# Query products ahead of the turning of x, value loads ahead of turnings, and upper query halves on POOL

**Profiler page.** One profiled execution on the slowest core, in us unless ns is written; L12 is line 12 of the kernel. 1 busy time (PEld: TensorE's weight loads), 2 busy tenths in 40 slices (PEclk: granted clock), 3 DMA queues, 4 the chain that ended last, 5 costly groups with the idle time before them and its releaser, 6 DMA issues.

```text
span 2087.5 us, 29195 instructions
## 1 busy us (share of the span) xinstructions
PE 2044.2 (98%) x11217; PEld 1112.9 (53%) x11217; DVE 1451.8 (70%) x2125; ACT 861.8 (41%) x1070; POOL 139.8 (7%) x104
## 2 busy tenths in 40 slices
PE   8798999999999999999999999999999999999999
PEld 4344444444444444444444444444444478888888
DVE  5785567877787788778877887778785764444443
ACT  4775345455445545544554455445543420000000
POOL 0241000000000000000000000000000101111110
PEclk9999999999999999999999999999999999999999
DMA  8966647656645664565466546654666445555541
GB/s 258 311 222 179 189 106 167 181 140 170 189 131 148 167 183 136 149 169 174 136 156 172 165 136 166 170 156 136 166 168 176 135 101 122 122 134 132 134 121 41
DMA packets 561842, 329.44 MB, mean 158 GB/s; under 512 B 489344, under 2 KB 489344, under 8 KB 557696
## 3 DMA queue, kind: packets, MB, share of 16 engines
q1 hardware_dynamic: 561792, 328.79, 58.4%
HBM read 139.99 MB, written 67.11 MB: 99 GB/s over the span
## 4 chain that ended last, share of the span: by engine, by line
PE 93%; DVE 2%; ACT 2%; DMA 2%; issue 1%; SPq 0%; POOL 0%; ACTq 0%; DVEq 0%
PE ps L857 32%; PE ps L868 31%; PE ps L944 19%; PE ps L921 4%; PE ps L848 3%; PE ps L787 2%; PE ps L707 1%; DMA work_region<-in_L_gnn_value_dram 1%; PE ps L714 1%; ACT work_region L1006 1%; PE ps L814 1%; DVE work_region L1301 0%; DVE stats L1278 0%; DMA work_region<-value_region 0%; ACT value_region L1023 0%
## 5 line engine op out<-in xcount | busy, mean ns | idle before, releaser
L868 PE MATMUL ps<-key_region,work_region 128*128 128x512 f16 x3072 | 670.5, 379 | 2.2 <-DVE work_region L1494 2.2
L857 PE MATMUL ps<-value_region,work_region 128*128 128x512 f16 x3072 | 668.1, 379 | 2.6 <-DMA work_region<-work_region 2.6
L857 PEld LDWEIGHTS ps<-value_region,work_region 128*128 128x128 f16 x3072 | 300.5, 98 | 365.3 <-issue 3.0
L868 PEld LDWEIGHTS ps<-key_region,work_region 128*128 128x128 f16 x3072 | 300.5, 98 | 364.5 <-issue 2.6
L1494 DVE SCALAR_TENSOR_TENSOR work_region<-ps,r_s,work_region 128x512 f32<-128x512 f32 x256 | 190.2, 749 | 153.8 <-PE ps L868 142.8
L1125 ACT ACTIVATE work_region<-work_region 128x1024 f32<-128x1024 f32 x128 | 134.8, 1053 | 349.4 <-DVE work_region L1461 349.4
L1666 DVE SCALAR_TENSOR_TENSOR work_region<-ps,sc,work_region 128x256 f32<-128x256 f32 (+3 forms) x112 | 84.0, 750 | 225.2 <-PE ps L944 225.2
L1467 DVE TENSOR_TENSOR work_region<-work_region 128x1024 f16<-128x1024 f32 x128 | 156.2, 1222 | 77.9 <-ACT work_region L1143 77.9
L944 PE MATMUL ps<-key_region,work_region 128*128 128x256 f16 x1792 | 198.2, 273 | 0.0
L944 PEld LDWEIGHTS ps<-key_region,work_region 128*128 128x128 bf16 x1792 | 175.3, 98 | 20.3
L1131 ACT ACTIVATE work_region<-work_region,nbias,sc 128x1024 f32<-128x1024 f32 x128 | 158.4, 1238 | 51.0 <-DVE nbias L1487 51.0
(11 more groups left out here) (159 smaller groups left out, 1445.2 us busy)
## 6 DMA issues: line engine op xcount, KB each, us to landing
work_region<-in_adj_dram SPq DMA_DIRECT2D x32, 2048.0 KB, 8.5
adj_scr<-work_region SPq DMA_DIRECT2D x128, 256.0 KB, 2.5
work_region<-in_L_gnn_value_dram SPq DMA_DIRECT2D x11, 1024.0 KB, 7.7
work_region<-in_x_dram SPq DMA_DIRECT2D x8, 1024.0 KB, 7.9
value_region<-in_L_gnn_key_dram SPq DMA_DIRECT2D x8, 1024.0 KB, 9.4
q_scr<-work_region SPq DMA_DIRECT2D x8, 1024.0 KB, 5.4
work_region<-q_scr SPq DMA_DIRECT2D x32, 256.0 KB, 8.0
work_region<-in_x_dram SPq DMA_DIRECT2D x32, 256.0 KB, 3.9
```

The costliest lines, as they stand in the source:

```text
L857: last = pe.matmul(bank(6 + b), pT[m][:, lh * (SC // P) + k, :], VV[:, (SC // P) * m + k, rh, :], start=(m == 0 and k == 0 and i == 0), st ...
L868: last = pe.matmul(bank(n % 4), qT[s[1]][:, lh, a, :], KT[:, rh, a, n * D:(n + 1) * D], start=(i == 0), stop=(i == 3 * DB - 1))
```

**Old kernel.**

- median of 3 runs: 2085.33 us (2084.99 to 2088.69)
- profiled execution, its own time: 2089.28 us
- its span: 2087.5 us
- PE, DVE, ACT, POOL busy: 98%, 70%, 41%, 7% of the span
- chain that ended last: PE 93%, DVE 2%, ACT 2%, DMA 2%
- PE busy, 60 to 100 us: 28.1 of 40 us
- PE busy, 200 to 240 us: 28.8 of 40 us
- DMA share, 40 to 100 us: 0.99 to 1.05

**Task.**

```python
h = relu(layernorm(x))
q, k, v = h @ Wq.T + bq, key @ Wk.T + bk, value @ Wv.T + bv
s = (q @ k.T) / 64 * adj
s = where(abs(s) < 1e-5, -1e9, s)
x = x + (softmax(s) @ v) @ Wm.T + bm
h = relu(layernorm(x))
return x + adj @ (h @ weight) + bias
```

**Patch.** PE makes the query products of group k before it turns x of group k+2, where it turned first. The shared maxima of the folded value weight are taken in group 3 instead of 2. POOL converts the query blocks to their upper halves before it subtracts; ScalarE no longer does. ScalarE's squares of the value scan move behind the third query block, and VectorE's scales ahead of its maxima and lower halves. A fifth home for value loads is added, groups 1 and 2 are loaded together, and later loads are issued before the turnings and stores that they stood behind. The split of group 5 moves from tile 1 to tile 0. The exponentials of tile 0 are put between three value evictions.

```diff
-        value_homes = [rows32(r, kb) for r, kb in ((R, 48), (R, 24), (VR, 48), (VR, 56))]
+        value_homes = [rows32(r, kb) for r, kb in ((R, 48), (R, 24), (VR, 48), (VR, 56), (VR, 8))]
...
-        SPLIT_AFTER = {(0, 1): 1, (0, 2): 2, (0, 4): 3, (0, 6): 4, (1, 0): 5, (1, 1): 6, (1, 2): 7}
+        SPLIT_AFTER = {(0, 1): 1, (0, 2): 2, (0, 4): 3, (0, 6): 4, (0, 7): 5, (1, 1): 6, (1, 2): 7}
-        HOME = (0, 1, 1, 1, 2, 3, 2, 3)
+        HOME = (0, 4, 1, 1, 2, 3, 2, 3)
...
+            def home_free(g):
+                sp.wait_ge(split_hi, g + 1)
+                sp.wait_ge(split_lo, g + 1)
...
             sp.wait_ge(q_product, DB * NG)
+            sp.wait_ge(keyT_made, 2 * GT)
             load_values(1)
+            load_values(2)
             store_queries(NG - 1)
...
             turn_values(1)
-            load_values(2)
+            home_free(2)
+            load_values(3)
+            sp.wait_ge(value_product, GT)
+            turn_values(2)
             keep_adj(0, 0)
             keep_adj(0, 1)
-            sp.wait_ge(value_product, GT)
-            turn_values(2)
-            load_values(3)
             keep_adj(0, 2)
...
             load_values(5)
+            home_free(4)
+            load_values(6)
             sp.wait_ge(value_product, 3 * GT)
             turn_values(4)
-            load_values(6)
+            home_free(5)
+            load_values(7)
             keep_adj(1, 0)
             sp.wait_ge(value_product, 4 * GT)
             turn_values(5)
-            load_values(7)
...
-            def lower_queries(k):
+            def split_queries(k):
                 for o in range(DB):
+                    pool.wait_ge(q32_made, DB * k + o + 1)
+                    if o == 0:
+                        wait_from(pool, q_stored[k % 2], 16 * (k // 2))
+                    pool.tensor_copy(qst[k % 2][:, :, 0, o, :], q32[:, o % 2, :].rearrange("p (s n) -> p s n", s=GT)).then_inc(q_hi, 1)
                     pool.wait_ge(q_hi, DB * k + o + 1)
...
-            SHARED_AT = {2: (2, 4, 5), NG - 2: (3, 2, 4)}
+            SHARED_AT = {3: (2, 4, 5), NG - 2: (3, 2, 4)}
...
             for k in range(NG - 1):
+                query_products(k)
                 if k >= 2 and k + 2 < NG:
                     turn_x(k + 2)
-                query_products(k)
...
             def query(k, o):
                 act.wait_ge(q_product, DB * k + o + 1)
                 if o >= 2 or k:
-                    act.wait_ge(q_hi, DB * k + o - 1)
                     act.wait_ge(q_lo, DB * k + o - 1)
...
-                act.wait_ge(q32_made, DB * k + o + 1)
-                if o == 0:
-                    wait_from(act, q_stored[k % 2], 16 * (k // 2))
-                act.copy(qst[k % 2][:, :, 0, o, :], q32[:, o % 2, :].rearrange("p (s n) -> p s n", s=GT)).then_inc(q_hi, 1)
...
-                if DMA_TURNED <= k + 2 < NG:
-                    upper_h(k + 2)
-                if k + 2 < NG:
-                    bound_values(k + 2)
+                if DMA_TURNED <= k + 1 < NG:
+                    upper_h(k + 1)
                 query(k, 0)
-                if k + 2 < NG:
-                    bound_root(k + 2)
...
                 query(k, 2)
+                if k + 2 < NG:
+                    bound_values(k + 2)
                 query(k, 3)
+                if k + 2 < NG:
+                    bound_root(k + 2)
...
-                        upper_values(late_values(n))
+                        if n == HC:
+                            for m, v in enumerate(late_values(n)):
+                                upper_values((v,))
+                                exponentials(0, tt[0], m)
+                            exponentials(0, tt[0], HC - 1)
+                        else:
+                            upper_values(late_values(n))
...
-                        if n == 4:
-                            for m in range(HC):
-                                exponentials(0, tt[0], m)
...
                 layernorm(group(k))
+                norm_scales(group(k))
+                if k == 5:
+                    spread_maxima(4, 5, 2)
+                if k > DMA_TURNED:
+                    lower_h(group(k - 1))
                 if k == 5:
                     copy_maxima(4, 5, 2)
...
-                if k > DMA_TURNED:
-                    lower_h(group(k - 1))
-                norm_scales(group(k))
```

More of the change, by code:

```diff
@@ L247, in program @@
         keyT_made, key_hi, key_lo = [sem(n) for n in ("keyT_made", "key_hi", "key_lo")]
-        value_loaded = [sem(f"value_loaded{b}") for b in range(4)]
+        value_loaded = [sem(f"value_loaded{b}") for b in range(5)]
         value_turned = [sem(f"value_turned{b}") for b in range(2)]
@@ L662, in _ @@
             for k in range(NG):
-                lower_queries(k)
+                split_queries(k)
             def add_bias(t):
@@ L1385, in _ @@
                 if k == 4:
-                    spread_maxima(4, 5, 2)
-                if k == 3:
                     dve.wait_ge(weight_evacuated, 15)
```

**After the run.** Run time went up by 0.74%.

| | before | after |
|---|---|---|
| median (6 runs each) | 2089.82 us | 2105.72 us |
| range | 2084.99 to 2094.33 us | 2101.84 to 2106.31 us |
| ratio after / before | | 1.0074 (95%: 1.0055 to 1.0093) |
| profiled execution, its span | 2087.5 us | 2100.1 us |
| first score product starts | 170.24 us | 186.32 us |

The kernel became 0.7% slower. In the profiled runs the query stage lost 16.1 us, the first two attention tiles won back 3.4 us, and nothing changed behind them: 12.6 us in all. The medians lie 15.9 us apart. The profiled run after is the fastest of its six, so some 3 us of the loss are in no profile shown here. The page of the kernel after has the busy time of each engine: TensorE and POOL work longer (2044.2 and 139.8 us before), ScalarE less (861.8 before).

What follows compares the result with a forecast made beforehand. TensorE, busy for 98% of the span, was taken to set the end. Gains of 6 us in the query stage and 12 and 2 us in the first attention step made 20 us: 2085.3 to 2065 us, range 2055 to 2077.

Steps and rivals of the forecast that it cites:

- The gap of 7.79 us in front of the turning of group 4: Query stage, TensorE: group 2's products partly fill this gap, products and turning end at 97 instead of 101.4 us, gaining 4.4 us.
- The 3.19 us gap in front of the last turning: Query stage, TensorE: this idle time goes, since turning 7 comes later in the order than its x; 3.19 us.
- About 3 us of new waiting for the last maxima: Query stage: group 6 directly follows turning 7, its maxima need lower halves and a 2.28 us key scan; about 3 us lost.
- POOL's conversion would not limit: Query stage: conversion plus subtraction takes 2.6 us a pair, 10.3 us a group, under TensorE's 10.5 of products plus turnings.
- The one way to slower: Query stage: POOL conversion at twice the subtraction, 3.9 us a pair, adds some 15 us, ending near 2088 us; slower 0.03.
- the 14 us of gain outside the query stage: First attention step: 12 us from the waits of 9.1 and 2.2 us, 2 us from two transposing waits.
- the waits of 9.1 and 2.2 us: First attention step: both come from split 2 behind its load, and go with about 2 us of low clock; 12 us gained.
- The two waits for turnings: First attention step: TensorE's transposing waits of 1.8 and 2.6 us shrink by 2 us.

**Why the prediction was wrong.**

The forecast was 20 us faster; the kernel took 1.0074 of the time before (2105.72 against 2089.82 us), 15.9 us more by the medians and 12.6 us more in the profiled runs.

The main cause is the new order of TensorE and ScalarE in the query stage. TensorE now turns a group of x behind the products instead of in front of them, so ScalarE makes its upper halves behind four evictions and a root (the square root in a layernorm) instead of before them. VectorE's lower halves, which need them, stand in VectorE's program in front of the next layernorm, and ScalarE's next evictions stand behind the root of that layernorm. The two wait for each other once a group: VectorE stood 8.70 and 6.80 us for upper halves, ScalarE 8.09 us for a layernorm. Two runs that differ in this order alone show what it costs. With the maximum of the value weight back in group 2 the changed kernel took 1.0089 of the time before, and with turning first and upper halves first on top of that 0.9982. The first score product came at 167.6 instead of 187.5 us, and the last two rounds, from one root to the next, took 14.1 and 13.6 us instead of 18.7 and 19.7. POOL converted in both. TensorE's order and ScalarE's were put back together and not taken apart.

Of the prediction, point by point:

- The gap of 7.79 us in front of the turning of group 4 was to take up products, worth 4.4 us. That step was right, and too small: products and turning were done at 92.4 us instead of about 101, 8.5 us earlier. (The layernorm in front was earlier too, its root at 80.11 instead of 82.89 us, and the turning took 1.91 instead of 3.67 us.) What it left out is the next step. TensorE then stood 7.95 us for ScalarE's eviction of the last block of group 2 before it could transpose the weight's maximum, and ran the next 24 products at the low clock (8.13 against 5.35 us). By 115.8 us the gain was a loss of 1.5 us. The place of that maximum was not to blame by itself: with it back in group 2 the wait was 12.26 us there and the kernel took 1.0089 of the time before.
- The 3.19 us gap in front of the last turning was to go "since turning 7 gets later in the order than its x". The gap did go (0.35 us was left), but the step failed, since it put nothing in the gap's place. TensorE stood 0.81, 2.31 and 0.82 us for evictions in groups 4 and 5, and 2.24 us before it turned group 6, until VectorE's lower halves of group 5 were done at 129.78 us. The step took the work of ScalarE and VectorE for something that comes at its own pace, while their round got longer. Groups 4 and 5 lost another 3.7 us.
- About 3 us of new waiting for the last maxima, for one set of lower halves and one key scan. The mechanism was right, the size was not: it was 9.47 us, and 2.4 us more at the low clock behind it. VectorE had three scans (6.66 us), two sets of lower halves (2.48 us each) and a fourth scan (2.28 us) in front of the maximum. The scans and the last lower halves stood there before too, but were done by 140.2 us, 5 us ahead of TensorE's use; now they came late, because VectorE had stood 8.70 and 6.80 us for upper halves. With the scans put into those idle times the wait was 1.52 us and the time 1.0021 of before, instead of 1.0074.
- POOL's conversion would not limit. Right: 0.77 us of conversion and 1.20 of subtraction a block, and with POOL converting but the old order of the stage the kernel took 0.9985 of the time before, the interval (0.9975 to 0.9994) clear of 1. The one way to slower that the prediction named was this conversion, so it had looked at the added work and not at the order. The 2088 us that it gave for that way is also not what its terms add up to: 2085.3 less the 14 us of gain outside the query stage, plus 15, is 2086.3.
- In the first attention tile the waits of 9.1 and 2.2 us were to go, with 2 us of low clock, worth 12 us. This step failed for most of its size: it brought 2.9 us. The early load did what it should: ScalarE had stood 5.28 us for it before the second split, and no longer does. But a chain of 7.66 us follows in either kernel from the start of that split to the next keys' upper halves (split on both engines, two adjacency checks on VectorE, their conversions on ScalarE), and I had read the whole wait as the load's. With one of the checks and its conversion moved to a later step, TensorE's wait fell from 3.74 to 2.59 us, in a single run. Without that, 3.7 of the 9.1 us stayed and all of the 2.2; the shorter wait still let the clock fall, and the low clock cost more than before (4.7 against 2.2 us: the turning of keys took 1.94 instead of 1.04 us in both, the 12 value products 4.82 and 4.04 instead of 2.75, and after the change the 12 score products 4.44 instead of 2.75). The two waits for turnings were to shrink by 2 us and shrank by 0.5: 3.4 us in all.

The sums, from the profiled runs: -8.5 (group 2), +10.0 (weight's maximum and group 3), +3.7 (groups 4 and 5), +10.9 (last maxima and group 6) make the 16.1 us of the query stage, and 3.4 us less behind it the 12.7 us at the first context product.

The rule that the loss rests on is visible in these rows: each of ScalarE's and VectorE's instructions starts behind the one in front of it in the program, whether or not its own data are there. ScalarE stood idle for 11.12 us in front of the root at 117.79 us, with the eviction of group 3's second block queued behind it, though TensorE had made that block by about 108.7 us. The Trainium skill has it in the page "PSUM — Partial Sum Buffer", section "Engine vs sequencer instructions": "ScalarE/VectorE/GpSimdE queues are strict FIFO". The trace agrees.

**What to carry to other kernels.**

When an instruction is moved to fill one engine's gap, follow its result on the engines that take it up: each of them has to move its own part too, and where two of them feed each other, add up one whole round before and after (here 14.1 and 13.6 us from root to root with turning first, 18.7 and 19.7 with products first) and compare it with the busy engine's work for a group. A wait that ends at a load is worth only the part of it that is not also filled by the work queued behind that load. Scans and other work that nobody waits for yet belong in front of an instruction that waits, not behind it: here that move alone brought the changed kernel from 1.0074 to 1.0021 of the time before.

**What the runs showed of the hardware that was not expected.**

VectorE and POOL slow each other. VectorE's row term of 512 elements, with two inputs in SBUF, takes 0.68 us with POOL idle; with POOL converting and subtracting beside it, it took 1.08 to 1.63 us (71.8 to 77.1 us of the kernel after), and four of them 5.2 us instead of 2.44. From 70.3 us on POOL's conversion took 1.07 and once 2.06 us instead of 0.61. The kernel before has row terms of 1.63 us too, beside POOL's subtraction. The Trainium skill's page "SBUF — State Buffer", section "SBUF: two separate sides", says that the two share a port pair as an exclusive lock, taken too by VectorE instructions with two inputs in SBUF while POOL's instruction reads SBUF; these durations agree. VectorE's timeline of the kernel after, one of the four and one beside an idle POOL:

```profile
71.83 1.10 DVE L1311 SCALAR_TENSOR_TENSOR work_region<-work_region 128x512 bf16<-128x512 f32 x1
...
112.23 0.68 DVE L1311 SCALAR_TENSOR_TENSOR work_region<-work_region 128x512 bf16<-128x512 f32 x1
```

A wait of TensorE costs more than itself. The granted clock moved between 1.2 and 2.4 GHz, with a mean of 0.85 of the upper level over 100 to 120 us, behind the wait of 7.95 us (0.63 over 101 to 108 us, 1.00 over 109 to 114), and the 24 products there took 2.8 us more than at full clock; behind 9.47 us it was 2.4 us. In the first attention tile a wait of 3.74 us that ended at 219.73 us was followed by 4.7 us of loss, more than a wait of 9.13 us cost before (2.2 us), with a mean of 0.54 over the 5 us from 221 us on against 0.66 over those from 210 us on before: a shorter wait did not mean a shorter stretch at the low clock.
